# Picking rows of small tables with float32r one-hot matmuls in place of bf16 bytes

### What is the reference?

```python
e = jnp.stack([tbl_0[ids[:, 0]], ..., tbl_31[ids[:, 31]]], axis=1)   # 512 x 32 x 128
dot = jnp.einsum('bnd,bmd->bnm', e, e)
z = dot[:, iu, ju]                                                   # pairs i < j
h = jnp.concatenate([z, dense_ctx], axis=1)
h = jnp.maximum(h @ W_top1 + b_top1, 0.0)                            # 512 -> 512
h = jnp.maximum(h @ W_top2 + b_top2, 0.0)                            # 512 -> 256
y = h @ W_top3                                                       # 256 -> 1
```

### What was edited?

The tables are no longer cut in bf16 halves and bytes. ScalarE rounds a table to float32r (`tab_hi`), VectorE subtracts that from the table (`tab_lo`), and both go through one matmul each per row, 16 for a table where there were 24, into one PSUM tile. The one-hot matrix is float32r, made from the int32 ids directly. One engine writes a picked table into `et` as float32, VectorE the even ones and ScalarE the odd ones, where both wrote a half of every one. Four PSUM tiles are in rotation in place of two. A table's slot is reloaded once `tab_lo` is made, no longer once its matmuls are done. The gathered rows are transposed as float32, three matmuls to a group in place of six, and copied as 32-bit words.

```diff
-        ident = sb("ident", [P, P], BF16)
+        ident = sb("ident", [P, P])
-        byte1 = sb("byte1", [P, 2, RPP * P], BF16)
-        byte0 = sb("byte0", [P, 2, RPP * P], BF16)
-        onehot = sb("onehot", [P, 2, RPP, S], BF16)
+        tab_hi = sb("tab_hi", [P, 2, RPP, P], F32R)
+        tab_lo = sb("tab_lo", [P, 2, RPP, P], F32R)
+        onehot = sb("onehot", [P, 2, RPP, S], F32R)
...
+        turned = turned_ps[:, :, 0:GROUP * N_GATHER]
+        picked = dots[:].rearrange("p (b c) s f -> p b (c s f)", b=N_PICK)
...
             for i in range(T_SLOTS, N_SMALL):
-                sp.wait_ge(small_picked, i - T_SLOTS + 1)
+                sp.wait_ge(lo_made, i - T_SLOTS + 1)
                 load_table(i)
...
         def place_group(copy, g):
             return copy(
-                et_halves[:, g * GROUP:(g + 1) * GROUP, 0:2 * N_GATHER].rearrange(
-                    "p s (f h) -> p s f h", h=2),
-                turned[:, g % 2].rearrange("p h (s f) -> p s f h", s=GROUP).bitcast(U16))
+                et[:, g * GROUP:(g + 1) * GROUP, 0:N_GATHER],
+                turned[:, g % 2].rearrange("p (s f) -> p s f", s=GROUP))
...
                 for c in range(CHUNKS):
-                    for h in range(2):
-                        mm = nc.tensor.transpose(turned[:, g % 2, h, c * P:(c + 1) * P],
-                                                 rows_half[:, g % RING, c, h], ident[:])
+                    mm = nc.tensor.transpose(turned[:, g % 2, c * P:(c + 1) * P],
+                                             rows_in[:, g % RING, c], ident[:])
...
                 for r in range(RPP):
                     pe.wait_ge(onehot_made, i * RPP + r + 1)
-                    nc.tensor.matmul(picked[:, i % 2, 0, :], tab_top[0:n, i % T_SLOTS, r],
-                                     onehot[0:n, i % 2, r, :],
-                                     start=(r == 0), stop=(r == RPP - 1))
-                pe.wait_ge(bytes_dve, i + 1)
-                pe.wait_ge(bytes_act, i + 1)
-                for r in range(RPP):
-                    for byte in (byte1, byte0):
-                        mm = nc.tensor.matmul(picked[:, i % 2, 1, :],
-                                              byte[0:n, i % 2, r * P:(r + 1) * P],
+                    for half in (tab_hi, tab_lo):
+                        if r == 0 and half is tab_hi:
+                            pe.wait_ge(hi_made, i + 1)
+                        if r == 0 and half is tab_lo:
+                            pe.wait_ge(lo_made, i + 1)
+                        mm = nc.tensor.matmul(picked[:, i % N_PICK, :], half[0:n, i % 2, r, :],
                                               onehot[0:n, i % 2, r, :],
...
             for i in range(N_SMALL):
-                nc.scalar.copy(small_half[:, i % 2, :], small_bc[:, i, :]).then_inc(small_halved, 1)
                 act.wait_ge(tab_loaded[i % T_SLOTS], 16 * (i // T_SLOTS + 1))
...
-                nc.scalar.mul(byte1[0:small_parts[i], i % 2, :], tab_byte[0:small_parts[i], i % T_SLOTS, :, 1], 256.0
-                              ).then_inc(bytes_act, 1)
-                if i >= 1:
+                nc.scalar.copy(tab_hi[0:n, i % 2], tab[0:n, i % T_SLOTS]).then_inc(hi_made, 1)
+                if i % 2 == 0 and i >= 2:
                     place_small(i - 1)
...
             def place_small(i):
                 dve.wait_ge(small_picked, i + 1)
-                nc.vector.tensor_copy(et_top[:, :, N_GATHER + i, 1], picked[:, i % 2, 0, :]
-                                      ).then_inc(top_placed, 1)
+                nc.vector.tensor_copy(et[:, :, N_GATHER + i], picked[:, i % N_PICK, :]
+                                      ).then_inc(small_dve, 1)
...
                 for r in range(RPP):
-                    nc.vector.tensor_scalar(onehot[:, i % 2, r, :], small_half[:, i % 2, :],
+                    nc.vector.tensor_scalar(onehot[:, i % 2, r, :], small_bc[:, i, :],
                                             row_num[:, r:r + 1], None, ALU.is_equal
                                             ).then_inc(onehot_made, 1)
-                nc.vector.tensor_copy(byte0[0:small_parts[i], i % 2, :], tab_byte[0:small_parts[i], i % T_SLOTS, :, 0]
-                                      ).then_inc(bytes_dve, 1)
-                if i >= 1:
+                dve.wait_ge(hi_made, i + 1)
+                nc.vector.tensor_tensor(tab_lo[0:n, i % 2], tab[0:n, i % T_SLOTS],
+                                        tab_hi[0:n, i % 2].bitcast(F32), ALU.subtract
+                                        ).then_inc(lo_made, 1)
+                if i % 2 == 1:
                     place_small(i - 1)
```

More of the change, by code:

```diff
@@ L52 @@
 T_SLOTS = 3
+N_PICK = 4
 SHIFT = [(r + HALF) % F for r in range(F)]
@@ L57 @@
 F32 = mybir.dt.float32
-F16 = mybir.dt.float16
+F32R = mybir.dt.float32r
 BF16 = mybir.dt.bfloat16
 I32 = mybir.dt.int32
-U16 = mybir.dt.uint16
-U8 = mybir.dt.uint8
 def small_features(rows):
@@ L95, in build @@
         rows_in = sb("rows_in", [P, RING, CHUNKS, P])
-        rows_half = rows_in[:].rearrange("p g c d -> p (g c d)").bitcast(BF16).rearrange(
-            "p (g c d h) -> p g c h d", g=RING, c=CHUNKS, h=2)
         small_bc = sb("small_bc", [P, N_SMALL, S], I32)
-        small_half = sb("small_half", [P, 2, S], F16)
         row_num = sb("row_num", [P, RPP])
@@ L102, in build @@
         tab = sb("tab", [P, T_SLOTS, RPP, P])
[L103 to L106, removed]
-        byte1 = sb("byte1", [P, 2, RPP * P], BF16)
-        byte0 = sb("byte0", [P, 2, RPP * P], BF16)
-        onehot = sb("onehot", [P, 2, RPP, S], BF16)
+        tab_hi = sb("tab_hi", [P, 2, RPP, P], F32R)
+        tab_lo = sb("tab_lo", [P, 2, RPP, P], F32R)
+        onehot = sb("onehot", [P, 2, RPP, S], F32R)
         et_flat = sb("et_flat", [P, S * F])
         et = et_flat[:].rearrange("p (s f) -> p s f", f=F)
-        et_top = et_flat[:].bitcast(BF16).rearrange("p (s f h) -> p s f h", f=F, h=2)
-        et_halves = et_flat[:].bitcast(U16).rearrange("p (s w) -> p s w", w=2 * F)
-        et_low = et_flat[:].bitcast(U16).rearrange("p (s f h) -> p s f h", f=F, h=2)
         mask_low = sb("mask_low", [P, HALF], I32)
@@ L131, in build @@
         turned_ps = psum("turned_ps", [P, 2, 512])
-        turned = turned_ps[:].rearrange("p b w -> p (b w)").bitcast(BF16).rearrange(
-            "p (b h n) -> p b h n", b=2, h=2)[:, :, :, 0:GROUP * N_GATHER]
+        turned = turned_ps[:, :, 0:GROUP * N_GATHER]
         dots = psum("dots", [P, QUADS, 4, F])
@@ L137, in build @@
         last_h1 = dots[:].rearrange("p (m c) s f -> p m (c s f)", m=M1)
-        picked = dots[:].rearrange("p (b h c) s f -> p b h (c s f)", b=2, h=2)
+        picked = dots[:].rearrange("p (b c) s f -> p b (c s f)", b=N_PICK)
         ids_loaded = sem("ids_loaded")
@@ L151, in build @@
         gathered = [sem(f"gathered{i}") for i in range(RING)]
-        small_halved = sem("small_halved")
         onehot_made = sem("onehot_made")
         small_picked = sem("small_picked")
-        top_placed = sem("top_placed")
-        low_placed = sem("low_placed")
+        hi_made = sem("hi_made")
+        lo_made = sem("lo_made")
+        small_dve = sem("small_dve")
+        small_act = sem("small_act")
         transposed = sem("transposed")
@@ L160, in build @@
         products_done = sem("products_done")
-        bytes_dve = sem("bytes_dve")
-        bytes_act = sem("bytes_act")
         own_act = sem("own_act")
@@ L286, in _ @@
             for i in range(N_SMALL):
[L287 to L290, removed]
+                if i >= N_PICK:
+                    pe.wait_ge((small_dve, small_act)[i % 2], (i - N_PICK) // 2 + 1)
                 n = small_parts[i]
@@ L293, in _ @@
                     pe.wait_ge(onehot_made, i * RPP + r + 1)
-                    nc.tensor.matmul(picked[:, i % 2, 0, :], tab_top[0:n, i % T_SLOTS, r],
-                                     onehot[0:n, i % 2, r, :],
-                                     start=(r == 0), stop=(r == RPP - 1))
-                pe.wait_ge(bytes_dve, i + 1)
-                pe.wait_ge(bytes_act, i + 1)
-                for r in range(RPP):
-                    for byte in (byte1, byte0):
-                        mm = nc.tensor.matmul(picked[:, i % 2, 1, :],
-                                              byte[0:n, i % 2, r * P:(r + 1) * P],
+                    for half in (tab_hi, tab_lo):
[4 more added lines that the diff above has]
+                        mm = nc.tensor.matmul(picked[:, i % N_PICK, :], half[0:n, i % 2, r, :],
                                               onehot[0:n, i % 2, r, :],
-                                              start=(r == 0 and byte is byte1),
-                                              stop=(r == RPP - 1 and byte is byte0))
+                                              start=(r == 0 and half is tab_hi),
+                                              stop=(r == RPP - 1 and half is tab_lo))
                 mm.then_inc(small_picked, 1)
@@ L312, in group_products @@
```

(36 more changed lines are left out.)

### Where does the old version spend its time?

How to read it: one execution, slowest core, us unless ns; L and a number is a source line. 1 busy time by engine, 2 the same in 40 slices (tenths; PEclk the granted TensorE clock), 3 DMA queues, 4 the chain that set the end, 5 groups by cost and what they waited for, 6 DMA issues and landing times. The chain is left out here.

```text
span 145.5 us, 2428 instructions
## 1 busy us (share of the span) xinstructions
PE 117.5 (81%) x858; PEld 86.8 (60%) x858; DVE 108.4 (74%) x266; ACT 77.3 (53%) x144; POOL 94.4 (65%) x102
## 2 busy tenths in 40 slices
PE   6308994677999999849959299998999999559593
PEld 2103441323445544449858299997999898549582
DVE  0155476678799999758898987889989999686501
ACT  3104171637879666465856547484485544656231
POOL 5377777778777777777777777777777777700000
PEclk9955999999999999999999869999999999995999
DMA  3998444444447994211122211222211122200000
GB/s 78 234 249 222 168 159 164 154 164 164 170 131 205 231 238 167 75 46 52 46 54 59 56 54 54 54 59 54 59 50 50 47 59 54 54 18 0 5 0 1
DMA packets 5885, 14.39 MB, mean 99 GB/s; under 512 B 2553, under 2 KB 2681, under 8 KB 5618
## 3 DMA queue, kind: packets, MB, share of 16 engines
q1 hardware_dynamic: 2658, 7.69, 17.4%
q0 software_dynamic: 3072, 6.30, 16.4%
q10 hardware_dynamic: 144, 0.26, 1.0%
HBM read 14.24 MB, written 0.00 MB: 98 GB/s over the span
## 5 line engine op out<-in xcount | busy, mean ns | idle before, releaser
L229 POOL DMA_INDIRECT rows_in<-table,row_of x96 | 92.3, 962 | 32.1 <-issue 28.0
L322 PE MATMUL dots<-et_flat 128*128 128x128 f32 x256 | 35.9, 288 | 3.6 <-DVE et_flat L509 2.3
L322 PEld LDWEIGHTS dots<-et_flat 128*128 128x128 f32 x256 | 32.0, 198 | 4.6 <-DVE et_flat L509 2.5
L301 PE MATMUL dots<-onehot,byte 125*128 125x512 bf16 x128 | 28.9, 379 | 0.0
L294 PE MATMUL dots<-onehot,tab 125*128 125x512 bf16 x64 | 16.7, 408 | 11.3 <-DMA tab<-table 11.3
L517 DVE TENSOR_SCALAR onehot<-small_half,row_num 128x512 bf16<-128x512 f16 x64 | 19.9, 381 | 5.4 <-ACT small_half L428 5.4
L256 DVE COPY z<-packed 32x64 f32<-32x64 f32 (+1 forms) x90 | 21.5, 239 | 2.8
L275 PE MATMUL turned_ps<-ident,rows_in 128*128 128x128 bf16 x192 | 16.6, 225 | 8.0 <-DVE et_flat L236 5.6
L301 PEld LDWEIGHTS dots<-onehot,byte 125*128 125x128 bf16 x128 | 12.5, 98 | 15.6 <-DVE byte L521 0.8
L416 ACT CAST et_flat<-dots 128x512 uint16<-128x512 f32 x8 | 20.0, 2500 | 2.4 <-PE dots L301 2.4
L256 ACT COPY z<-packed 32x64 f32<-32x64 f32 (+1 forms) x54 | 15.4, 284 | 11.1 <-DVE packed L556 10.0
(11 more groups left out here) (32 smaller groups left out, 65.8 us busy)
## 6 DMA issues: line engine op xcount, KB each, us to landing
tab<-table SPq DMA_DIRECT2D x8, 500.0 KB
small_bc<-small_ids SPq DMA_DIRECT2D x1, 1536.0 KB, 19.4
rows_in<-table,row_of POOLq DMA_INDIRECT x96, 2.6
w_sb<-w SPq DMA_DIRECT2D x1, 1024.0 KB, 9.1
w_sb<-w SPq DMA_DIRECT2D x1, 512.0 KB, 9.3
small_bc<-small_ids ACTq DMA_DIRECT2D x1, 256.0 KB, 5.4
small_bc<-small_ids SPq DMA_DIRECT2D x1, 256.0 KB, 10.4
dense_at<-dense SPq DMA_DIRECT2D x16, 2.0 KB
```

What stands on the lines that cost most here:

```text
L229: nc.gpsimd.indirect_dma_start(out=rows_in[:, g % RING, c, :], out_offset=None, in_=table, in_offset=bass.IndirectOffsetOnAxis(ap=row_of[: ...
L301: mm = nc.tensor.matmul(picked[:, i % 2, 1, :], byte[0:n, i % 2, r * P:(r + 1) * P], onehot[0:n, i % 2, r, :], start=(r == 0 and byte is b ...
L322: mm = nc.tensor.matmul(dots[:, c], four, four, start=True, stop=True)
```

### What were the times without the change?

| What | Value |
|---|---|
| median of two runs | 148.47 us |
| the profiled execution, its span | 145.5 us |
| TensorE busy, VectorE busy, ScalarE busy, GpSimd busy | 117.5, 108.4, 77.3, 94.4 us |
| 96 gathers on GpSimd (L229), mean | 962 ns |
| 192 transposes (L275), mean | 225 ns |
| copy of a transposed group into `et` (L236), VectorE and ScalarE, mean | 984 and 852 ns |
| copy of a picked table into `et`, ScalarE (L416), mean | 2500 ns |
| bytes of a table, ScalarE (L432), mean | 1057 ns |
| TensorE idle for table loads before picks (L294) | 11.3 us |

### Faster or slower?

New time over old: 1.059, so slower.

The changed kernel took 156.25 us, median of two runs (155.72 and 156.78), against 148.47 us before: a ratio of 1.059, 95% interval 1.052 to 1.067. It is slower, and outside the range that was forecast. The profiled execution has a span of 155.0 us.

What follows compares the result with a forecast made beforehand. GpSimd's row gathers were taken to pace the end, unchanged. Only the last group's work after them would gain, -0.3 to -0.8 us against a median of 148.47 us, giving 147.5 us, between 144.0 and 151.5 us.

Steps and rivals of the forecast that it cites:

- the gathers pace the end: GpSimd's 96 row gathers, one about every 1.25 us, set the end; TensorE idles 0.88 us for the last group's DMA.
- the change does not touch the gathers: GpSimd's row gathers stay as they were, from 5.9 to 126.2 us, one about every 1.25 us.
- VectorE's new work: Per table on VectorE: 32-bit one-hots, 3 to 4.8 us, the remainder about 1.1 us, and a write every second table.
- The picks: Table picks, ending near 63 us before the change, would end between 8 us earlier and 8 us later.
- VectorE's list for a table: VectorE's one-hots, remainder and scattered write in the table picks: 6.2 us before, 5.4 to 7.2 us after.
- The slack: About 8 us of idle TensorE between 64 and 129 us, which a later end of the table picks would eat.
- The feared slow float32r matmul: In the table picks, 512-column matmuls take several passes: at some 0.9 us each, kernel about 195 us; two passes, about 151.
- The tail: About 16.7 us of serial work after the last gathered rows; ScalarE's last copy shrinks from 0.80 to about 0.45 us.

### Why was the prediction wrong?

The main cause: the change slowed the gathers, which set the end of the kernel, from another engine. GpSimd's 96 indirect DMAs went from 92.3 to 100.4 us and the last started 8.4 us later, because VectorE's new 32-bit work from SBUF (the comparisons that make the one-hot matrix, and the subtraction) holds GpSimd up. With one edit, the ids of the comparisons read from PSUM, the kernel took 149.02 us in place of 156.25; with the subtraction left out as well, 147.45 us, about the time of before.

- **That the gathers pace the end: right.** The forecast saw that TensorE had caught up with them and waited for rows in the last groups. The time moves with the start of the last gather: 125.1 us with both of these edits, 127.5 us with the ids in PSUM alone, 131.8 us without the subtraction alone and 134.6 us in the changed kernel go with 147.45, 149.02, 153.14 and 156.25 us.
- **That the change does not touch the gathers: wrong, and this is the step that failed.** Their code is unchanged, and 1.25 us for each was carried over as a constant. But in the first 62 us gathers now took up to 2.07 us where they met comparisons with int32 in and float32r out, or the subtraction with two SBUF inputs, and the 96 grew by 8.1 us. Part of this could be read before: the maximum of 1312 ns beside a median of 944 ns said that something held single gathers up, and before the change the three longest (1.20, 1.23 and 1.31 us, begun at 11.09, 33.96 and 39.33 us) each ran beside VectorE's copy of the lowest bytes of a table.
- **How far VectorE's new work reaches.** It was weighed only by its own time, as if VectorE could cost nothing but VectorE's time. The same comparisons from PSUM, on ids in float32, were slower (741 ns for 483) and the kernel 7.2 us quicker. The Trainium skill states, on the page "SBUF — State Buffer", section "Who interferes with whom", that VectorE in a two-port mode and GpSimd share one pair of ports, that whichever issues first blocks the other fully, and that an instruction with two SBUF inputs contends with GpSimd's reads. The traces agree for a gather that comes second to a subtraction: begun 0.09 us behind its start, one took 1.94 us for 0.94. Rows of comparisons show both more and less than one instruction's wait: without the subtraction one gather waited for the rest of sixteen comparisons, 4.05 us, and in another such row four took 1.18 to 1.28 us. The page "VectorE: DVE Perf Modes" of the Trainium skill, section "Why PSUM operands drop a tier", says that an operand in PSUM rules out the two-port mode. That agrees with the comparisons from PSUM, which were slower and, with the subtraction left out too, left no gather over 1.1 us. That it is the ports, and not something else about reading SBUF or the type of the ids, is argued from these pages and not measured on its own; why the 16-bit comparisons of before, from SBUF to SBUF too, cost so little is open.
- **The picks: put too long, and of no weight.** VectorE's list for a table was put at 5.4 to 7.2 us after 6.2 us before. The 6.2 us counted eight comparisons at their mean of 382 ns, 3.06 us, but they overlap, and a row of eight took 2.33 to 2.61 us. After the change a row took about 3.25 us, the subtraction 1.22 us and a write, for every second table, 1.09 us: about 5.0 us. The picks were to end up to 8 us earlier or later; the first products came at 62.16 us, 1.6 us earlier. With the ids read from PSUM they came at 70.06 us, and that kernel was 7.2 us quicker than the changed one. The slack held.
- **The feared slow float32r matmul: did not come.** This was the way in which the forecast saw a slower end, so the chance that it gave to one was not for what happened. At a granted clock of 1.00 (the level of 2.4 GHz) they mostly follow one another every 0.23 us, much as the bf16 ones did before (16 in 3.62 us). From 29.6 to 34 us, behind 3.85 us in which TensorE had idled, the granted clock was 0.50 (1.2 GHz) and it was every 0.43 us. It was 0.43 us from 14.6 to 17.2 us too, where the profile gives 1.00; no run says why. Nowhere was it the 0.9 us that had been feared.
- **The tail: right in kind, lost in the changed kernel.** ScalarE's copy of the last group shrank from 0.80 to 0.48 us, where 0.45 us was forecast. From the start of the last gather to the end of the span it was 145.5 - 126.2 = 19.3 us before, 18.6 us with the ids read from PSUM alone and 18.9 us with the subtraction left out alone, a gain of 0.4 to 0.7 us, as forecast. In the changed kernel it was 20.4 us, since the last 32 matmuls of layer 1 took 5.20 us and not 3.84 us. TensorE had idled 2.95 us ahead of them (1.49 us before the change), and the granted clock was 0.50 (the level of 1.2 GHz) from 144 to 147 us and 0.99 after; before, it was 1.00 (2.4 GHz) from 136 us on. The kernel with the ids in PSUM and no subtraction shows the same, 5.47 us after 2.65 us of idling and a tail of 20.3 us. This explains about 1 us of the span beside the 8.4 us of the gathers.

### What carries over to other kernels?

When one engine's stream of small DMA issues sets the end, ask of every edit on another engine whether it shares something with that stream, not only whether it adds to its own list. Compare the maximum of an instruction's duration with its median, and lay the long ones beside the other engines in order of time: a gather of 2 us among gathers of 0.94 us points to what held it up. Here a slower VectorE comparison that reads PSUM (741 ns) was worth 7 us of the kernel over a quicker one that reads SBUF (483 ns).

### What was not expected of the hardware?

- A gather can wait through the rest of a row of VectorE instructions, not just one: with the subtraction left out, one took 4.05 us under sixteen 32-bit comparisons of about 0.41 us each (6.59 / 16). It need not: in another row of sixteen in the same trace four gathers took 1.18 to 1.28 us. No run says what decides it.
- The 16-bit comparisons of the kernel before also went from SBUF to SBUF and followed one another every 0.3 us, yet held the gathers up little: 92.3 us for 96, against 91.1 us with the ids in PSUM and no subtraction. Why they leave more room was not tried.
- Writing a picked table into `et` as float32 with the same stride of 32 words of 32 bits took 1.09 us on VectorE, where one 16-bit half had taken 2.49 us.
